# Letting the second attention's first projections stand inside the MLP's last batch, with no barrier between the two stages

## The edit

The barrier between the MLP and the second attention is gone (the other two stay). Five of the six LEAD jobs move into the MLP's last batch, behind slices 4 to 8 (the third value projection ahead of slice 9's second product), with their copies and splits on ACT and DVE; the two moves through memory are issued there too. The sixth job stays behind the MLP's last product. The last batch's final addition takes row tiles 2 and 3 first, and the first scores wait for these two alone (`tail_free`), since `s_ps` now lies over them. Buffers change places so that what is used early lies over nothing that the MLP still needs; each stack becomes two tensors. In the later batches, the query projection of the next batch's first group stands at the fourteenth head of the batch instead of the thirteenth, and the key projection at place C of that head instead of place A.

```diff
             def turn(b, first, last):        # mlp, SyncE
...
                     early["xtl1"](eng)
+                    early["second_moves"](eng)
                 eng.wait_ge(res_done, b + 1)
...
                 for m in range(HM):          # mlp, ScalarE
...
+                    if last and m in (5, 6):
+                        early["second_high"](eng, m - 5)
...
                     if last:                 # mlp, VectorE
+                        if m >= 5:
+                            early["second_low"](eng, m - 5)
                         continue
...
-                for t in range(RT):
+                for n, t in enumerate((2, 3, 0, 1)):
                     end_ = eng.scalar_tensor_tensor(x1_of(b)[:, t, :], y_ps[:, t, :], proj_scale[:, 0:1], x1_of(b)[:, t, :],
                                                     ALU.mult, ALU.add)
+                    if last and n < 2:
+                        end_.then_inc(tail_free, 1)
...
                         hidden(m + 1)        # mlp, TensorE
...
+                    if last and m == HM - 1:
+                        early["second_project"](eng, 4)
                     eng.wait_ge(hlo_done, HM * b + m + 1)
...
                     end_.then_inc(mlp_used, 1)
+                    if last and 4 <= m < 8:
+                        early["second_project"](eng, m - 4)
...
-        QK = [((-4, "A"), (-3, "A")), ((0, "A"), (1, "C")), ((3, "A"), (3, "C")), ((8, "A"), (8, "C"))]
+        QK = [((-3, "A"), (-3, "C")), ((0, "A"), (1, "C")), ((3, "A"), (3, "C")), ((8, "A"), (8, "C"))]
...
-            for job in LEAD:
-                run(job)
+            run(eng, LEAD[-1])
             eng.wait_ge(strip_zero, 1)
             for s in range(LAST):
                 if s < NH:
...
+                    if s == 0:
+                        early["rows_free"](eng, 1)
                     scores(s, (3,))
+                    if s == 0:
+                        early["rows_free"](eng, 2)
                     scores(s, (2, 0))
...
+    LAST_BARRIER = 2
+
     def program(eng, name):
         for k, stage in enumerate(stages):
-            begin(eng, k)
+            if k < LAST_BARRIER + 1:
+                begin(eng, k)
             stage[name](eng)
-            if k + 1 < len(stages):
+            if k < LAST_BARRIER:
                 end(eng)
```

More of the change, by code:

```diff
@@ L1527, in mlp_stage @@
         w_in1 = [sem(f"w_attn_in{h}") for h in range(2)]
-        whi_done, wlo_done = sem("w_attn_hi"), sem("w_attn_lo")
+        whi_done, wlo_done, tail_free = sem("w_attn_hi"), sem("w_attn_lo"), sem("tail_free")
         sign_turned, sign_copied = sem("sign_turned"), sem("sign_copied")
@@ L1586, in sp, with residual_stored, inputs_used, weights_split @@
             turns(eng, turn)
-            eng.wait_ge(xt_stored, 32 * BATCH)
-            eng.wait_ge(res_stored, 16 * BATCH)
+        def residual_stored(eng, n=BATCH):
+            eng.wait_ge(res_stored, 16 * n)
+        early["residual_stored"] = residual_stored
+        def inputs_used(eng):
+            eng.wait_ge(hid_done, HM * BATCH)
+            eng.wait_ge(xt_stored, 32 * BATCH)
+        early["inputs_used"] = inputs_used
+        def weights_split(eng):
+            eng.wait_ge(wlo_done, 2 * BATCH)
+        early["weights_split"] = weights_split
+        def rows_free(eng, n):
+            eng.wait_ge(tail_free, n)
+        early["rows_free"] = rows_free
         def pool(eng):
@@ L1780, in second_attention @@
         xt = [sb(st, f"x2t_{s}", [P, KC, SEQ], F32R) for s in ("hi", "lo")]
-        vf = sb(st, "v2_rows", [P, RT, D])
+        plain = {w: sb(st, w + "2_hi_lo", [P, 2, SEQ], F32R) for w in "qk"}
+        stack = {"q": [None, None], "k": [None, None]}
+        for w, half in (("q", 1), ("q", 0), ("k", 0)):
+            stack[w][half] = sb(st, f"{w}2_stack{half}", [3 * HD, HPG, SEQ], F32R, side="right")
+        vf = sb(st, "v2_rows", [P, RT, D], side="right")
+        stack["k"][1] = sb(st, "k2_stack1", [3 * HD, HPG, SEQ], F32R, side="right")
+        nmax = sb(st, "nmax_l1", [P, 2, RT])
+        rsum = sb(st, "rsum_l1", [P, 2, RT, HPG])
+        rinv = sb(st, "rinv_l1", [P, 2, RT, 2])
         strip = sb(st, "v2_strip", [P, 2, RT, 2, 192], F32R)
-        plain = {w: sb(st, w + "2_hi_lo", [P, 2, SEQ], F32R) for w in "qk"}
-        stack = {w: sb(st, w + "2_stack", [3 * HD, 2, HPG, SEQ], F32R) for w in "qk"}
         moved = {w: dram(w + "2_moved", (GROUPS, P, 2, SEQ)) for w in "qk"}
@@ L1789, in second_attention @@
         ptl = sb(st, "pt_lo_l1", [P, 2, TRI], F32R)
-        nmax = sb(st, "nmax_l1", [P, 2, RT])
-        rsum = sb(st, "rsum_l1", [P, 2, RT, HPG])
-        rinv = sb(st, "rinv_l1", [P, 2, RT, 2])
         oraw = sb(st, "o_raw_l1", [P, SEQ])
@@ L1797, in second_attention @@
         res = sb(st, "res_l1", [P, 2, D])
-        s_ps = ps(st, "s_ps_l1", [P, 2, SEQ])
+        pj = ps(st, "pj_l1", [P, 2, SEQ])
         t_ps = ps(st, "t_ps_l1", [P, 3 * SEQ])
         o_ps = ps(st, "o_ps_l1", [P, SEQ])
-        pj = ps(st, "pj_l1", [P, 2, SEQ])
+        s_ps = ps(st, "s_ps_l1", [P, 2, SEQ])
         st.close()
@@ L1887, in load_res, with move, first_moves @@
             eng.dma_start(res[:, n % 2, :], res_t[n]).then_inc(res_in[n % 2], 16)
-        def sp(eng):
[L1890 to L1900, removed]
+        def move(eng, w, g):
+            freed(eng, (w, g, 0))
+            eng.dma_start(moved[w][g], plain[w][:].bitcast(F32)).then_inc(moved_out[w], 16)
+            if g:
+                eng.wait_ge(stack_in[w], 48 * g)
+            if g >= 2:
+                eng.wait_ge(s_done, 3 * HPG * (g - 1))
+            eng.wait_ge(moved_out[w], 16 * (g + 1))
+            for n, s_ in enumerate(STACK[w]):
+                eng.dma_start(stack[w][g % 2][n * HD:(n + 1) * HD].bitcast(F32),
+                              moved[w][g][:, s_, :].rearrange("(j d) n -> d j n", d=HD)).then_inc(stack_in[w], 16)
+        def first_moves(eng):
+            move(eng, "q", 0)
+            move(eng, "k", 0)
+        early["second_moves"] = first_moves
+        def sp(eng):
             def handle(job):
@@ L1904, in handle @@
                 if what in "qk":
-                    move(what, g)
+                    move(eng, what, g)
                     if what == "k" and g % PER == PER - 1 and g + 1 < GROUPS:
@@ L1917, in sp @@
             load_res(eng, 1)
-            for job in LEAD:
-                handle(job)
+            early["residual_stored"](eng)
             for s in range(LAST):
@@ L1927, in pool, with high, first_high @@
         def pool(eng):
+            early["inputs_used"](eng)
             eng.memset(strip[:].rearrange("p g k j c -> p (g k j) c")[:, :, 64:128].bitcast(F32), 0.0).then_inc(strip_zero, 1)
-        def act(eng):
[L1931 to L1936, removed]
+        def high(eng, job):
+            w, g, _ = job
+            made(eng, job)
+            if g:
+                eng.wait_ge(moved_out[w], 16 * g)
+            nc.scalar.activation(plain[w][:, 0, :], bank(job), ACT.Copy, scale=SCALE if w == "q" else 1.0).then_inc(qh_done, 1)
+        def first_high(eng, n):
+            early["weights_split"](eng)
+            high(eng, LEAD[n])
+        early["second_high"] = first_high
+        def act(eng):
             def strip_hi(g):
@@ L1965, in job_at @@
                 if what in "qk":
-                    high(job)
+                    high(eng, job)
                 elif what == "back":
@@ L1971, in job_at @@
                     nc.scalar.copy(oth[:, g % PER, :], bank(job)).then_inc(oh_done, 1)
-            high(("q", 0, 0))
-            high(("k", 0, 0))
+            eng.wait_ge(strip_zero, 1)
             strip_hi(0)
@@ L2002, in act, with low, v_copy, first_low @@
                     strip_hi(strips_at(s))
-        def dve(eng):
[L2005 to L2016, removed]
+        def low(eng, job):
+            w, g, _ = job
+            eng.wait_ge(qh_done, 2 * g + (w == "k") + 1)
+            free(eng.scalar_tensor_tensor(plain[w][:, 1, :], bank(job), SCALE if w == "q" else 1.0,
+                                          plain[w][:, 0, :].bitcast(F32), ALU.mult, ALU.subtract), job)
+        def v_copy(eng, job):
+            _, b, t = job
+            made(eng, job)
+            if b:
+                eng.wait_ge(vl_done, PER * b)
+            free(eng.tensor_copy(vf[:, t, :], bank(job)), job)
+        def first_low(eng, n):
+            early["weights_split"](eng)
+            early["residual_stored"](eng, BATCH - 1)
+            (low if n < 2 else v_copy)(eng, LEAD[n])
+        early["second_low"] = first_low
+        def dve(eng):
             def strip_lo(g):
@@ L2038, in job_at @@
                 if what in "qk":
-                    low(job)
+                    low(eng, job)
                 elif what == "v":
-                    v_copy(job)
+                    v_copy(eng, job)
                 elif what == "rows":
@@ L2066, in job_at @@
```

(46 more changed lines are left out.)

## The computation

```python
xn = _layernorm(x, axis=-1)
x = x + _L1_attn_ref(xn, w_qkv, w_out) + _L1_ffn_ref(xn, w_fc, w_proj)

def _L1_attn_ref(x, w_qkv, w_out):            # 16 heads of 32, causal, b=4 s=512
    qkv = (x @ w_qkv).reshape(b, s, 3, 16, 32)
    q, k, v = qkv[:, :, 0] / sqrt(32), qkv[:, :, 1], qkv[:, :, 2]
    scores = where(causal_mask, einsum('bqhd,bkhd->bhqk', q, k), NEG)
    return einsum('bhqk,bkhd->bqhd', softmax(scores), v).reshape(b, s, 512) @ w_out

def _L1_ffn_ref(x, w_fc, w_proj):             # ternary weights, hidden width 1280
    h = square(relu(einsum('bsd,hd->bsh', x, ternarize_weight(w_fc))))
    return einsum('bsh,dh->bsd', h, ternarize_weight(w_proj))
```

## Baseline

| what | value |
|---|---|
| median time | 1612.2 us |
| the profiled execution's own time; its span | 1611.95 us; 1609.9 us |
| PE busy, DVE busy, ACT busy | 91%, 61%, 49% |
| mean granted TensorE clock | 0.96 |
| granted clock in 1120-1130, 1130-1140, 1140-1150, 1150-1160 us | 0.85, 0.64, 1.00, 0.71 |
| granted clock in 1220-1230, 1230-1240, 1240-1270 us | 0.80, 0.86, 1.00 |
| PE busy in 1220-1230 us | 4.71 us of 10 |
| the last LEAD value copy, 1151.06 us; the two halves of its split | 0.69 us; ACT 0.71 us, DVE 0.76 us |
| PE's wait for the first key stack, before 1155.54 us | 4.5 us |
| load of `x2t_lo` for the second batch | starts 1217.98 us, takes 10.03 us |

### One profiled run, no edit

How to read it: one execution, slowest core, us unless ns; L and a number is a source line. 1 busy time by engine, 2 the same in 40 slices (tenths; PEclk the granted TensorE clock), 3 DMA queues, 4 the chain that set the end, 5 groups by cost and what they waited for, 6 DMA issues and landing times.

```text
span 1609.9 us, 25434 instructions
## 1 busy us (share of the span) xinstructions
PE 1468.3 (91%) x9236; PEld 1277.4 (79%) x9236; DVE 981.4 (61%) x1427; ACT 783.1 (49%) x1380; POOL 318.5 (20%) x341
## 2 busy tenths in 40 slices
PE   4879989799999999999999969899798998998997
PEld 4767789689998999999999857677576887877875
DVE  6576546356667666656665446553276676675674
ACT  3366545234344444444344255445275666565563
POOL 7714212074444334000000042100000000000000
PEclk9979989899999999999999979999799999999998
DMA  6844378757665767665666263333345354453531
GB/s 216 232 108 150 119 252 270 260 200 245 226 226 197 235 233 227 203 230 187 223 220 213 74 222 138 129 151 118 119 117 166 97 148 140 125 148 106 140 99 39
DMA packets 169019, 279.67 MB, mean 174 GB/s; under 512 B 10737, under 2 KB 94193, under 8 KB 166898
## 3 DMA queue, kind: packets, MB, share of 16 engines
q1 hardware_dynamic: 153954, 235.19, 45.5%
q0 software_dynamic: 9552, 33.04, 6.0%
q10 hardware_dynamic: 5440, 10.49, 1.7%
HBM read 218.38 MB, written 60.29 MB: 173 GB/s over the span
## 4 chain that ended last, share of the span: by engine, by line
PE 68%; DVE 11%; DMA 10%; ACT 5%; issue 4%; SPq 1%; POOL 0%; ACTq 0%; DVEq 0%; POOLq 0%
PE up L1442 25%; PE y_ps L1459 12%; PE pj_l L2127 11%; PE o_ps_l L2160 3%; DMA x<-r_d 3%; PE t_ps_l L2151 3%; PE mlp_ps L1753 2%; DVE w_lo L1371 2%; DMA x2t_lo<-xt_lo 2%; PE s_ps_l L2141 2%; PE hid_ps L1737 2%; DMA w_raw<-in_L_ffn_w 2%; PE pj_l L989 2%; ACT w_hi L1315 1%; DMA k_moved<-k_hi_lo 1%
## 5 line engine op out<-in xcount | busy, mean ns | idle before, releaser
L1442 PE MATMUL up<-xs_hi,w_hi 128*128 128x256 f32 x1280 | 360.4, 282 | 12.3 <-DVE w_lo L1371 9.7
L1442 PE MATMUL up<-xs_lo,w_hi 128*128 128x256 f32 x1280 | 359.2, 281 | 0.0
L1442 PE MATMUL up<-xs_hi,w_lo 128*128 128x256 f32 x1280 | 358.9, 280 | 0.0
L1371 DVE TENSOR_TENSOR w_lo<-w_raw,w_hi 128x3072 fp32r<-128x3072 f32 x80 | 272.5, 3406 | 123.1 <-ACT w_hi L1315 122.3
L1442 PEld LDWEIGHTS up<-xs_hi,w_hi 128*128 128x128 f32 x1280 | 242.7, 190 | 19.8 <-DVE w_lo L1371 12.6
L1442 PEld LDWEIGHTS up<-xs_lo,w_hi 128*128 128x128 f32 x1280 | 242.5, 189 | 2.7
L1442 PEld LDWEIGHTS up<-xs_hi,w_lo 128*128 128x128 f32 x1280 | 242.6, 190 | 0.0
L1315 ACT CAST w_hi<-w_raw 128x3072 fp32r<-128x3072 f32 x80 | 221.5, 2769 | 31.4 <-DMA w_raw<-in_L_ffn_w 18.1
L1950 ACT ACTIVATE p_l<-s_ps_l,nmax_l 128x512 f32<-128x512 f32 (+3 forms) x256 | 133.5, 528 | 97.0 <-DVE nmax_l L2026 96.1
L2026 DVE TENSOR_REDUCE nmax_l<-s_ps_l 128x1 f32<-128x512 f32 (+3 forms) x256 | 113.4, 484 | 109.4 <-PE s_ps_l L2144 108.4
L1336 ACT ACTIVATE silu<-up 128x512 f32<-128x512 f32 x80 | 48.0, 600 | 220.5 <-PE up L1442 220.5
(11 more groups left out here) (302 smaller groups left out, 2969.7 us busy)
## 6 DMA issues: line engine op xcount, KB each, us to landing
w_raw<-in_L_ffn_w SPq DMA_DIRECT2D x240, 512.0 KB, 4.7
q_stack<-q_moved SPq DMA_DIRECT2D x60, 256.0 KB, 4.4
k_stack<-k_moved SPq DMA_DIRECT2D x60, 256.0 KB, 4.6
q_moved<-q_hi_lo SPq DMA_DIRECT2D x20, 512.0 KB, 2.6
k_moved<-k_hi_lo SPq DMA_DIRECT2D x20, 512.0 KB, 4.1
y_d<-y_rows ACTq DMA_DIRECT2D x20, 512.0 KB, 3.5
xin<-in_L_attn_x SPq DMA_DIRECT2D x4, 1024.0 KB, 6.6
xn_d<-xin SPq DMA_DIRECT2D x4, 1024.0 KB, 4.7
```

Of the source, the lines that this page charges most:

```text
L1371: eng.tensor_tensor(wlo[s][:], raw[:, r, :], whi[s][:].bitcast(F32), ALU.subtract).then_inc(wlo_done, 1)
L1442: last = eng.matmul(up_ps[q][n][:, j * SLOTS:(j + 1) * SLOTS], w[s][:, at], v[:, k, :], start=(step == 0), stop=(step == 3 * KC - 1))
```

## Forecast, written ahead of the run

The prediction took PE (TensorE) as the engine that sets the time where the change acts. It summed 1612.2 - 14 (boundary) - 10 (waits for rows) - 4 (slowed projections) = 1584 us, range 1577 to 1593.

## Timing with the edit

New time over old: 0.9861, so faster.

The changed kernel took 1589.2 us (median of four runs, 1586.48 to 1596.22) against 1612.88 us for the kernel before (median of four runs, 1611.37 to 1618.69). The ratio is 0.9861, 95% interval 0.9829 to 0.9893, so it is faster by 1.1 to 1.7%.

The account below looks back on a forecast made before the run.

Parts of the forecast that it names:

- The sum: Whole kernel: 14 us off at the boundary, 10 and 4 us off at later batches, from 1612.2 to 1584 us.
- The boundary: Between MLP and attention: first maximum at about 1143.3 us, 13 us earlier, and perhaps 1 us more from a higher clock.
- The later batch changes: Three later batches: 10 us less PE waiting for transposed rows and 4 us from faster projections behind those waits.
- The clock part: Later batches: projections behind the waits, 5.12 us against 3.06 undisturbed, win back most of 2 us three times: 4 us.
- The idle part: Later batches: of PE's 12.0 us of waiting for transposed rows in three places, 10 us go.
- I count 10 of the 12: Later batches: one head later (about 4 us) the rows have nearly landed, so 10 of 12 us of waiting go.
- I expect no wait there: Later batches, moved key projection: two heads with a value projection each remain for a move of about 12 us.
- The way to the other side: MLP slices held up (five, 2 us each), key stacks late (6 us, three batch changes), clock low at both: 1613 us.
- The sum for that side: Whole kernel if the opposing effects come: 1612 + 10 + 18 - 27 = 1613 us.

## Looking back

### Why the prediction was right, and which terms were off

The main cause of the measured outcome: TensorE sets the time, and the change fills its pauses with its own later work. From the last weight split of the MLP to the attention's first maximum, TensorE was busy for 51.2 of 63.8 us before, and for 49.7 of 49.7 us after. At the three later batch changes its idle time fell from 17.4 to 10.5 us, and its busy time for the same instructions by 3.7 us at a higher clock. From the MLP's last batch on, 26.2 us went from the profiled run, 15.5 at the boundary and 10.7 behind it.

- **The direction and the mechanism were right.** The forecast was 1584 us with a range of 1577 to 1593; measured were 1589.2 us, in the range. The sum promised 28 us, the parts on which the change acts gave 26.2 us in the profiled pair, and the medians differ by 23.7 us. In the profiled pair the changed kernel was 4.6 us later before any moved work began, 3.3 us of it already at the MLP's first matmul, behind code that is the same in both; without this offset in the one pair 26.2 us would show, not 21.6.
- **The boundary: 14 us forecast, 15.5 measured.** The step was: six projections of 2.72 us one after the other, then a copy and a split, then the first maximum, 13 us earlier than before, and 1 us more from the clock. Counted from the last weight split, it came 14.1 us earlier, and the first four heads took 1.35 us less. The five moved projections lengthened the way to the MLP's final addition by 12.7 us (44.8 in place of 32.1), not 13.6: a wait of 0.8 us for a relu split, which stood there before, is gone too. The last 4.9 us came out as forecast, but in part by luck: the copy waited for VectorE's own final addition of 2.73 us, which the sum leaves out and which ended at 1144.78 us, and the sixth projection ran beside it and ended at 1144.73 us. With the barrier put back into the changed kernel alone, 11.4 of the 15.5 us were lost: a wait of 7.2 us for the last addition and the store of the residual rows, then one projection that took 5.5 us in place of about 2.8, and a slower start of the heads. The remaining 4.1 us go with having the projections and the stacks early: with the barrier back, too, TensorE had no wait for the first key stack, which was 4.5 us before. Traces of kernels with the same boundary differ by 0.5 to 0.9 us here.
- **The later batch changes: 14 us forecast, 10.7 measured.** This is the term that was mis-sized. With the query and key projections put back to their old place, the changed kernel took 11.7 us more in these heads, and its median rose by 10.1 us; with these projections moved alone, the kernel before took 12.4 us less there, and its median fell by 10.5 us. So 10.7 to 12.4 us is their worth, and 14 was too much.
  - The clock part was right: 4 us forecast, and the busy time of TensorE in these stretches fell by 3.7 us for the same instructions, with the granted clock at 1.00 in place of 0.95 to 0.98.
  - The idle part was not: the step "I count 10 of the 12" us of waiting failed. The wait for the transposed rows vanished whole, but idle time fell by 6.9 us in the changed kernel's trace and by 8.1 and 8.2 us in two other kernels with the same place of the projections (the kernel before with this place alone, and the changed kernel with the barrier put back). Other waits stood behind the vanished one. TensorE's waits for the exponentials rose from 6.0 to 7.4 us from head 10 on: in the head that lost its query projection, nothing now hides them (0.54 us ahead of the last scores of head 12). Waits for a key stack, none of which stood there before, made 2.7 us (1.1 and 1.3 us in the two other kernels).
  - "I expect no wait there", of the key projection that moved closer to its use, failed too: 1.23 us ahead of head 16 and 0.31 us ahead of head 48. The key's way through memory took 11.8 us, as the forecast had it, but it began so late that the last piece landed at 1240.92 us, and head 16's first matmul started at 1241.02. With the key projection half a head earlier both waits were gone, in one execution. The third wait, 1.19 us at head 44, is for a group that the change doesn't move: its first transfers were slower in this execution (4.5 us for the query and 6.2 us for the key, where four other traces have 3.2 and 4.6 to 4.7), and why stays open.
- **The way to the other side did not come.** In the MLP's last batch the copies and splits on VectorE and ScalarE held nothing up: TensorE had no idle time in it from the last weight split on. The sum for that side, 1613 us, also took off 27 us although its own condition, a clock that stays low at both places, leaves 23 of the 28; it should have read 1617 us.

The lowered clock after a pause shows in rows: the twelve matmuls of a projection took 5.50 us after the 7.2 us at the barrier, in a stretch with a granted clock of 0.66, and 2.8 us in a busy stretch at 1.00. The Trainium skill, in the page "TensorE: Matmul & The Clock Gate", section "The HAM clock gate", says that "the default state is throttled, and activity releases the throttle", with 1.2 and 2.4 GHz as its two levels. These rows agree.

The page "DMA: Bandwidth & Descriptors" of the Trainium skill, section "Rules for kernel authors", advises to issue a transfer early and to wait for it late. The trace after agrees: the first moves to the stacks are issued at 1118.39 us and 1125.01 us, the last of them lands at 1130.94 us, the first scores that read them start at 1144.57 us, and the wait of 4.5 us is gone.

### What to carry to other kernels

A barrier can cost more than its wait row says: here it showed 7.2 us and was worth 11.4 us in the profiled stretches, since TensorE came back at a lower clock and the first heads ran slower. Where a bottleneck engine pauses at a stage's edge, look for its own later work that needs nothing of the stage's end, and give each buffer that is used early a place whose old content is no longer read.

When a single long wait is taken out of a software pipeline, don't book it in full. Look for the waits of other engines that it hid in the same head, and check how late each moved producer may be; here removing 12.0 us of it took away 6.9 to 8.2 us of idle time.

### What the runs showed of the hardware that was not expected

- A pause of 3.4 to 4.4 us of TensorE costs more than itself: the projection behind it took 4.18 to 5.12 us in place of 3.06. Pauses of 2.9 to 3.8 us in the kernel with the projections put back were each followed by one of 5.46 us, so the shorter pause wasn't the cheaper one. In the kernel before, the three stretches with such a pause had a granted clock of 0.95 to 0.98, and without the pause it was 1.00.
- Code that is the same in all six kernels took 923.2 to 929.7 us up to the MLP's first matmul in six traces, each of one execution. That spread of 6.5 us is over a quarter of what this change brings, so lengths between marks inside the traces told the parts apart better than the times of single executions could.
